# Attention with a maximum: the weighted sums of a tile in two halves of 256 queries, between score fills and row fills

**Profiler page.** One profiled execution on the slowest core, in us unless ns is written; L12 is line 12 of the kernel. 1 busy time (PEld: TensorE's weight loads), 2 busy tenths in 40 slices (PEclk: granted clock), 3 DMA queues, 4 the chain that ended last, 5 costly groups with the idle time before them and its releaser, 6 DMA issues. The chain is left out here.

```text
span 8266.0 us, 104099 instructions
## 1 busy us (share of the span) xinstructions
PE 5981.3 (72%) x35272; PEld 1718.2 (21%) x35301; DVE 6622.8 (80%) x11562; ACT 5205.0 (63%) x8393; POOL 754.9 (9%) x394
## 2 busy tenths in 40 slices
PE   5699996589998455543554777767888784899977
PEld 1111112111111111110110111134444441111113
DVE  5999981599995599999997999966655666999933
ACT  3388885168889355543554999954555550888892
POOL 1000000000000000000000000054444550000000
PEclk8699998689999655555556999988989995999998
DMA  7100000300000000000002000000000002000001
GB/s 217 36 17 2 17 1 30 88 3 16 17 2 1 20 12 8 8 8 4 11 5 49 17 12 6 2 29 14 14 9 14 11 4 57 3 17 16 2 1 47
DMA packets 112268, 175.09 MB, mean 21 GB/s; under 512 B 14817, under 2 KB 94725, under 8 KB 106750
## 3 DMA queue, kind: packets, MB, share of 16 engines
q1 hardware_dynamic: 111774, 168.91, 8.1%
HBM read 125.66 MB, written 43.21 MB: 20 GB/s over the span
## 5 line engine op out<-in xcount | busy, mean ns | idle before, releaser
L1026 DVE TENSOR_REDUCE a_partial<-a_row 128x2 f32<-128x988 f32 x2496 | 2829.4, 1182 | 235.4 <-PE a_row L908 147.8
L991 ACT ACTIVATE a_prob<-a_score 128x512 f32<-128x512 f32 x4896 | 2646.0, 594 | 359.1 <-PE a_score L921 358.8
L517 ACT COPY m_rows<-m_score 128x1536 f32<-128x1536 f32 (+1 forms) x640 | 760.7, 1250 | 847.5 <-DVE m_edge L568 692.2
L932 PE MATMUL a_acc<-a_prob,a_v_all 128*9 128x512 f32 x9792 | 1290.3, 599 | 0.6 <-ACT a_prob L991 0.6
L908 PE MATMUL a_row<-a_kg,a_qn 54*128 54x494 bf16 x4992 | 1007.8, 405 | 342.9 <-DVE a_partial L1026 232.7
L576 DVE MAX8 m_cand<-m_rows 128x8 f32<-128x192 f32 x4352 | 1213.8, 332 | 13.3 <-ACT m_rows L517 13.3
L921 PE MATMUL a_score<-a_qb,a_kg 54*128 54x512 bf16 x4896 | 959.3, 389 | 216.8 <-ACT a_prob L991 136.3
L496 PE MATMUL m_score<-m_kb,m_qb 54*128 54x512 bf16 (+1 forms) x1664 | 765.6, 607 | 415.5 <-ACT m_rows L517 349.8
L798 DVE SCALAR_TENSOR_TENSOR a_prob<-a_score,a_prob 128x1024 f32<-128x1024 f32 x816 | 924.9, 1211 | 37.8 <-ACT a_prob L774 37.8
L774 ACT ACTIVATE a_prob<-a_score,a_lower 128x1024 f32<-128x1024 f32 x816 | 865.9, 1111 | 84.9 <-PE a_score L715 34.3
L921 PEld LDWEIGHTS a_score<-a_qb,a_kg 54*128 54x128 bf16 x4896 | 234.9, 93 | 1620.8 <-ACT a_prob L991 1592.4
(11 more groups left out here) (303 smaller groups left out, 5806.8 us busy)
## 6 DMA issues: line engine op xcount, KB each, us to landing
kst<-kv_parts SPq DMA_DIRECT2D x48, 384.0 KB, 3.9
a_kg<-kst SPq DMA_DIRECT2D x60, 306.0 KB
vst<-kv_va SPq DMA_DIRECT2D x48, 288.0 KB, 4.2
e_cb<-comb SPq DMA_DIRECT2D x25, 512.0 KB
a_kg<-kst SPq DMA_DIRECT2D x60, 204.0 KB
a_v_all<-vst SPq DMA_DIRECT2D x3, 3672.0 KB
qst<-q_parts SPq DMA_DIRECT2D x24, 256.0 KB
a_kg<-kst SPq DMA_DIRECT2D x60, 102.0 KB
```

What stands on the lines that cost most here:

```text
L517: act.copy(rows[i][:, c * CH:c * CH + n], score[(i * NCH + c) % 2][:, 0:n]).then_inc(copied, 1)
L932: last = pe.matmul(acc[32 * j:32 * j + VW, :], v_all[:, k, u // NQC * G + j, :], prob[tile % PROBS][:, j // 2, j % 2, :], start=(k == 0), ...
L991: act.activation(prob[tile % PROBS][:, j // 2, j % 2, :], score[use % 3][:, :], ACT.Exp).then_inc(slot_out, 1)
L1026: dve.tensor_reduce(partial[:, u % 2, 2 * item:2 * item + 2, c], row[use % 2][:, :, 0:CW], AX, ALU.max).then_inc(reduced, 1)
```

**Starting point.**

| | before |
|---|---|
| median of 3 runs | 8265.49 us (8264.18 to 8266.59) |
| profiled execution | 8267.8 us, span 8266.0 us |
| TensorE matmul busy | 5981.3 us (72%) |
| VectorE busy | 6622.8 us (80%) |
| ScalarE busy | 5205.0 us (63%) |
| mean granted TensorE clock | 0.832 |
| row maxima on VectorE (L1026) | 2829.4 us, x2496, 1182 ns each |
| exponentials on ScalarE (L991) | 2646.0 us, x4896, 594 ns each |
| sums on TensorE (L932) | 1290.3 us, x9792, 599 ns each |

**Task.**

```python
scores = jnp.einsum('bhid,bhjd->bhij', q, k) * scale
scores = jnp.where(mask[:, None, None, :], -jnp.inf, scores)
attn = jax.nn.softmax(scores, axis=-1)
out = jnp.einsum('bhij,bhjd->bhid', attn, v)
...
x = x + jnp.tanh(g_xattn[3]) * _L3_xattn_ref(_layernorm(x, axis=-1), ctx_1024, mask_BxS2_bf0, ...)
```

**Change tried.** The sums of a tile are split by queries: four matmuls of 256 queries, then four of the other 256, each with the same weights. The order on TensorE becomes: second score pair, first half of the sums, first row fill, first score pair of the next tile, second half of the sums, remaining row fills. Both halves add into the same bank; the bank's start flag is set in the first half only, and the semaphore `summed` counts once, after the second.

```diff
--- before.py
+++ after.py
@@ -921,18 +921,21 @@
                     pe.matmul(score[(use + half) % 3][:, :], kg[u // NQC % 2][rows, pair, k * P:(k + 1) * P],
                               qb[u % 2][rows, pair, :], start=True, stop=True).then_inc(scored, 1)
 
-            def sums(tile):
+            def sums(tile, part):
                 u, k = tile // KT, tile % KT
-                if tile == 0:
+                columns = slice(part * (QC // 2), (part + 1) * (QC // 2))
+                if tile == 0 and part == 0:
                     pe.wait_ge(v_loaded, 16)
-                if k == 0 and u:
+                if k == 0 and u and part == 0:
                     pe.wait_ge(ob_ready, u)
-                pe.wait_ge(slot_out, slot_use(tile, G - 1) + 1)
+                if part == 0:
+                    pe.wait_ge(slot_out, slot_use(tile, G - 1) + 1)
                 for j in range(G):
-                    last = pe.matmul(acc[32 * j:32 * j + VW, :], v_all[:, k, u // NQC * G + j, :],
-                                     prob[tile % PROBS][:, j // 2, j % 2, :], start=(k == 0), stop=(k == KT - 1),
-                                     skip_group_check=True)
-                last.then_inc(summed, 1)
+                    last = pe.matmul(acc[32 * j:32 * j + VW, columns], v_all[:, k, u // NQC * G + j, :],
+                                     prob[tile % PROBS][:, j // 2, j % 2, columns], start=(k == 0 and part == 0),
+                                     stop=(k == KT - 1 and part == 1), skip_group_check=True)
+                if part == 1:
+                    last.then_inc(summed, 1)
 
             def turn(u):
 
@@ -971,12 +974,17 @@
                     turn(u + 1)
                 if k == HEADS_AT and u:
                     heads(u - 1)
+                pairs = row_pairs(tile)
                 if tile:
-                    sums(tile - 1)
+                    sums(tile - 1, 0)
+                row_fills(tile, pairs[:1])
                 if tile + 1 < UNITS * KT:
                     scores(tile + 1, 0)
-                row_fills(tile, row_pairs(tile))
-            sums(UNITS * KT - 1)
+                if tile:
+                    sums(tile - 1, 1)
+                row_fills(tile, pairs[1:])
+            sums(UNITS * KT - 1, 0)
+            sums(UNITS * KT - 1, 1)
             heads(UNITS - 1)
 
         @block.scalar
```

**After the run.** Change in run time: -2.7%.

The kernel after took 8038.94 us (median of 4 runs, 8030.19 to 8044.95) against 8266.04 us before: a ratio of 0.9725, 95% interval 0.971 to 0.9741, or 227 us less. The forecast was 8220 us with a range of 8190 to 8256: right in direction, five times too small in size.

What follows compares the result with a forecast made beforehand. The prediction took VectorE to bound tiles with row fills, and ScalarE with its score wait the last 56 or so of each stage. Sum: 8265 - 35 (score waits) - 15 (row-fill spacing) + 5 (half clock) = 8220 us, range 8190 to 8256.

Steps and rivals of the forecast that it cites:

- A score fill stands behind the sums, and half the sums free TensorE in time, 0.21 us a tile: Last 56 or so tiles of each stage, without row fills: the 0.21 us score wait vanishes, saving 35 us in all.
- While row fills run VectorE bounds, so those tiles gain little: Tiles with row fills, 2.45 us each: VectorE's reductions fill 189.2 us of 200, with 2.9 us of waiting.
- The row fills come evenly spaced, so VectorE's wait for them halves, worth 15 us: Tiles with row fills: fills half a tile apart halve VectorE's 2.9 us wait per 200, 15 us over some 2,590 us.
- TensorE pays 0.2 us more a tile, and it fits: Every tile: each half's own start and tail add about 0.2 us; TensorE's estimated 2.2 us stream still fits in 2.42 us.
- The first tiles at the half clock lose 5 us: First tiles of each stage, at the half clock: a loss that takes 5 us off the gain.

**Why the direction was right and the size wrong.**

**The main cause.** TensorE works through its matmuls in order, and ScalarE needs a new pair of score fills every two exponentials, every 1.08 us. Before, all the sums of a tile (0.98 us until TensorE is free, and 0.31 us for the score pair ahead of them) stood between one score pair and the next: 1.29 us. The pair started the moment the sums let TensorE go, some 0.3 us after the exponential that freed its buffers had ended (7287.73 and 7287.40 us). Each tile thus made ScalarE wait 0.21 us, with or without row fills (the scores from which VectorE takes the row maxima of the next unit; a unit is 51 tiles). With the sums in halves each gap holds 0.31 + 0.55 + 0.22 = 1.08 us, and the wait is gone. 0.21 us x 1,224 tiles are 257 us; ScalarE's wait for score fills fell by 358.8 - 98.4 = 260 us in the trace and the span by 231 us. The 98.4 us that are left are 122 waits of 0.8 us on average, most of them at the turns of the units and in the tiles that get a third row fill; waits of this kind were there before too (358.8 - 257 = 102 us). With half of the sums left out and the old order kept, the kernel took 8050.8 us instead of 8267.6: shortening what stands ahead of the score pair is enough. Too much work on TensorE as such was not the limit: after the change its sums are busy 236 us more, and the kernel is faster.

**The 30 us between 260 and 231** are other time of ScalarE, by the two traces: its copies of the sums wait 12.8 us more (3.5 to 16.3 us), idle time that the profile puts down to nothing is 12 us more, and the exponentials are busy 3.4 us more. The 12 us go with a new limit: where row fills run the tile is now 2.19 us and not 2.16, because VectorE's two reductions take 2.19 us. Why the copies wait longer was not tested.

**"A score fill stands behind the sums, and half the sums free TensorE in time, 0.21 us a tile": right.** The half took 0.55 us until TensorE was free. In the last tiles of a stage, which have no row fills, the tile went from 2.38 us to 2.15 us: 192 exponentials in 103.28 us without a gap.

**"While row fills run VectorE bounds, so those tiles gain little": wrong, and this step failed.** It counted the 0.21 us for the 168 tiles without row fills and left out the 1,056 others, where 0.21 us are 222 us. The 2.45 us that it took for a tile with row fills is a mean over ordinary tiles of 2.37 us, ScalarE's wait included, and the longer waits at the turn from one unit to the next. VectorE was read as full because from 7200 to 7400 us its reductions were busy 189.2 of 200 us, 1183 ns each. But the record of one reduction overlaps the start of the next. Where VectorE works alone, at the start of a stage, it takes one every (31.80 - 1.18) / 28 = 1.09 us:

```profile
1609.21 31.80 DVE L1026 TENSOR_REDUCE a_partial<-a_row 128x2 f32<-128x988 f32 x29
```

166 reductions of 1.09 us are 181 us of the 200, and VectorE's limit, at 104 fills for 51 tiles, is 2.22 us a tile on average; by the length of the records it would be 2.41. A small gap ahead of each reduction hid in the overlap. In ordinary tiles with row fills the kernel before started one every (15.43 - 1.18) / 12 = 1.19 us, in a run that the profile shows without a gap:

```profile
7310.21 15.43 DVE L1026 TENSOR_REDUCE a_partial<-a_row 128x2 f32<-128x988 f32 x13 [0.74 <-PE a_row L908]
```

A run of 90 reductions took 106.67 us before (from 2222.91 us) and 98.53 us after (from 2224.23 us). The run that shows that VectorE did not bound: with each reduction 0.20 us shorter (400 of the 494 columns read) and all else as before, the kernel took 8175.5 us, where a kernel bound by VectorE would have lost nearly all of 2496 x 0.196 = 489 us, and its tile stayed at 2.37 us. VectorE was close behind, though: since the change it has no gap left in these tiles, so half a tile cannot be made shorter than its 1.09 us by work on TensorE or ScalarE alone. The Trainium skill, Perfetto Trace Analysis, section "Per-instruction lifecycle: what the profiler-reported window actually captures", says that the recorded window of a Vector or Scalar instruction runs on through the acknowledgement of its writes, while the next may begin to prefetch before that; 1.18 us recorded against 1.09 us from start to start agrees. The same page's section "Identifying the Most-Contended Engine" holds occupancy to be a fair measure for VectorE; here it was not: an occupancy of 95% hid a tenth of free time.

**The row that spoke against it was at hand.** From 7200 to 7400 us ScalarE's exponentials waited 22.6 us for score fills, over 81.5 tiles 0.28 us a tile, eight times VectorE's 2.9 us. The forecast used that wait only where no row fills run. The timeline of a tile with row fills shows the same 0.21 us.

**"The row fills come evenly spaced, so VectorE's wait for them halves, worth 15 us": beside the point, and its size not confirmed.** Half of 2.9 us in 200, over 2,590 us, would be 19 us and not 15. VectorE's wait for row fills fell from 147.8 to 127.6 us over the whole kernel, but from 7200 to 7400 us, where the 2.9 us were read, it rose to 6.0. The spacing alone, with whole sums, cost 182 us. But the change needs it: with the halves in place and both row fills last the kernel took 8340.2 us, 73 us more than before, because one gap then holds 1.31 us of work.

**"TensorE pays 0.2 us more a tile, and it fits": right.** The sums' busy time rose from 1290 to 1526 us, 0.19 us a tile; by the time until TensorE goes on to the next matmul it is 2 x 0.55 - 0.98 = 0.12 us. Where both halves run directly one after the other, the split costs only 10 us in the whole kernel (8274.7 against 8264.6 us); the larger price comes when other matmuls stand between the halves. TensorE's stream is now 2.16 us a tile, as long as ScalarE's and just under VectorE's 2.19.

**"The first tiles at the half clock lose 5 us": right in sign, too large.** At the start of the first stage, where the granted clock is 0.50 and then rises, the first twelve exponentials took 8.8 us before (334.88 to 343.67 us) and 9.4 us after (335.36 to 344.72 us). The other two stages were not compared. From 300 to 400 us ScalarE's instructions still went from 109 to 116.

**What to carry to other kernels.**

On an engine that works in order, measure the gap between two uses that feed the same consumer and compare it with how long that consumer can live on what it has; a regular wait of the consumer, equal in every tile, is the tell. Cut the longest item so that each gap fits, and share the other work out among the gaps, since one overfull gap takes all of the gain. Before an engine is called full, take its pace from a stretch where it works alone, not from the mean length of its records: the other engines' waits in the same stretch must agree. Then work out how far off the next limit is: here two reductions of 1.09 us left room for 0.18 us in the tile of 2.37 us, and the change used it up.

**What the runs showed of the hardware.**

- Reductions of 128 x 988 float32 from PSUM have records of 1.18 us but follow one another every 1.09 us; exponentials of 128 x 512 have records of 0.594 us and follow one another every 0.54 us.
- Four float32 matmuls of 512 queries side by side hold TensorE for 0.98 us, four of 256 for 0.55 us; eight of 256 in a row again 0.98 us.
- With half of the sums left out, TensorE's granted clock fell from 1.00 to 0.50 in the tiles without row fills (2.4 to 1.2 GHz), and ScalarE's pace from 90 to 73 instructions in 50 us with it. The Trainium skill, TensorE: Matmul & The Clock Gate, section "Part 1: The HAM clock gate", ties the clock to how busy the array has been of late; this agrees: from 1100 to 1150 us, with row fills, TensorE was busy 39.2 of 50 us and the clock stayed at 1.00, from 1150 to 1170 us, where they end, it was busy 6.7 and 6.4 of 10 us, and from 1170 us on the clock was 0.50. The kernels before and after kept 1.00 from 1150 to 1240 us, with TensorE busy 47.2 and 43.0 us from 1150 to 1200 us.
